# A graph-network kernel: another order of the first loads, folds and gate products

**Profiler page.** One profiled execution on the slowest core, in us unless ns is written; L12 is line 12 of the kernel. 1 busy time (PEld: TensorE's weight loads), 2 busy tenths in 40 slices (PEclk: granted clock), 3 DMA queues, 4 the chain that ended last, 5 costly groups with the idle time before them and its releaser, 6 DMA issues.

```text
span 422.8 us, 6824 instructions
## 1 busy us (share of the span) xinstructions
PE 406.9 (96%) x1876; PEld 311.8 (74%) x1876; DVE 381.8 (90%) x868; ACT 352.7 (83%) x700; POOL 218.4 (52%) x241
## 2 busy tenths in 40 slices
PE   6998999999999999999999999999998999999992
PEld 6676877787868778787868777778876686867771
DVE  2679898999999999999999997899989899989896
ACT  3575779798989899898989988669898799999993
POOL 3242362619466491937558291565446655165615
PEclk9999999999999999999999999999999999999998
DMA  8564234216043151606234171123460340204002
GB/s 249 196 246 136 95 145 149 101 50 239 36 170 130 50 225 50 250 25 223 77 105 173 46 275 50 58 106 149 142 246 0 115 159 3 99 2 173 28 25 74
DMA packets 15300, 51.49 MB, mean 122 GB/s; under 512 B 1824, under 2 KB 2720, under 8 KB 11296
## 3 DMA queue, kind: packets, MB, share of 16 engines
q1 hardware_dynamic: 14400, 50.34, 33.3%
q10 hardware_dynamic: 864, 0.73, 0.5%
HBM read 46.86 MB, written 4.19 MB: 121 GB/s over the span
## 4 chain that ended last, share of the span: by engine, by line
PE 85%; DVE 7%; DMA 2%; ACT 2%; issue 2%; POOL 1%; ACTq 0%; POOLq 0%; DVEq 0%
PE p_agg L644 18%; PE p_gat L758 11%; PE p_r_nat L587 5%; PE p_z L587 5%; PE p_z L588 5%; PE p_z L589 5%; PE p_r_nat L588 5%; PE p_r_nat L589 5%; PE p_r_nat L703 4%; PE p_gat L794 3%; PE p_hn L587 2%; PE p_hn L589 2%; PE p_hn L588 2%; PE p_in L587 2%; PE p_in L589 2%; PE p_in L588 2%
## 5 line engine op out<-in xcount | busy, mean ns | idle before, releaser
L644 PE MATMUL p_agg<-edge,nat_lo 128*128 128x512 f32 x188 | 74.6, 397 | 1.2 <-issue 1.2
L644 PE MATMUL p_agg<-edge,nat_hi 128*128 128x512 f32 x188 | 73.6, 391 | 0.0
L463 POOL TENSOR_TENSOR hT_lo<-hT,hT_hi 128x512 fp32r<-128x512 f32 x32 | 43.9, 1371 | 51.9 <-ACT hT_hi L1153 51.9
L438 POOL TENSOR_TENSOR x_div<-x,inv_sum 128x512 f32<-128x512 f32 x14 | 15.5, 1107 | 89.9 <-DVE inv_sum L1750 78.5
L758 PE MATMUL p_gat<-prob,x_div 128*128 128x512 f32 x112 | 50.3, 592 | 0.0
L1732 DVE CUSTOM_DVE_ANT_0 prob<-prob,off 128x512 f32<-128x512 f32 x64 | 48.7, 769 | 1.2 <-ACT prob L1186 1.1
L1192 ACT ACTIVATE prob<-prob,neg_max 128x512 f32<-128x512 f32 x64 | 46.2, 729 | 0.0
L644 PEld LDWEIGHTS p_agg<-edge,nat_lo 128*128 128x128 f32 x188 | 35.3, 188 | 9.4 <-issue 1.9
L1123 ACT ACTIVATE agg_hi<-p_agg 128x512 fp32r<-128x512 f32 x48 | 28.9, 601 | 15.0 <-PE p_agg L644 11.4
L428 POOL TENSOR_TENSOR prod<-y,wa_mid 128x1024 f32<-128x1024 f32 x15 | 35.9, 2394 | 10.4 <-DVE y L1685 10.4
L1149 ACT ACTIVATE p_in<-p_in,cols 128x512 f32<-128x512 f32 x48 | 32.0, 666 | 11.1 <-DVE p_in L1650 11.0
(11 more groups left out here) (156 smaller groups left out, 1156.0 us busy)
## 6 DMA issues: line engine op xcount, KB each, us to landing
adjT_in<-in_adjT SPq DMA_DIRECT2D x16, 1024.0 KB, 5.6
adj_in<-in_adj SPq DMA_DIRECT2D x15, 1024.0 KB, 4.9
x_nat<-in_x SPq DMA_DIRECT2D x16, 256.0 KB, 2.6
hT<-in_xT SPq DMA_DIRECT2D x16, 256.0 KB, 2.6
x_res<-in_x SPq DMA_DIRECT2D x15, 256.0 KB, 5.1
out<-out_nat SPq DMA_DIRECT2D x15, 256.0 KB, 4.1
adj_in<-in_adj SPq DMA_DIRECT2D x4, 256.0 KB, 7.2
w_all<-in_weights ACTq DMA_DIRECT2D x2, 192.0 KB, 5.6
```

Of the source, the lines that this page charges most:

```text
L463: nc.gpsimd.tensor_tensor(hT_lo[g % RING][:, :], hT[g % RING][(k + 1) % 2][:, :], hT_hi[g % RING][:, :].bitcast(f32), ALU.subtract).then_i ...
L644: last = nc.tensor.matmul(p_agg[:, :], part[g % RING][:, s * D:(s + 1) * D], edge[g % RING][:, s, :], start=(s == 0 and part is nat_lo), s ...
```

**Timings so far.**

- median of 3 runs (lowest to highest): 424.87 us (424.28 to 425.23)
- profiled execution: 424.63 us, span 422.8 us
- TensorE (PE) busy: 406.9 us, 96% of the span
- VectorE (DVE) busy: 381.8 us, 90%
- ScalarE (ACT) busy: 352.7 us, 83%
- GpSimd (POOL) busy: 218.4 us, 52%
- chain that ended last: PE 85%, DVE 7%, DMA 2%, ACT 2%, issue 2%, POOL 1%
- TensorE's granted clock, whole span: 0.996 of full speed
- DMA, 5 to 10 us from the start: 340 GB/s, all engines busy

**Reference program.**

```python
A = (adj != 0).astype(x.dtype)
h = x
for i in range(3):
    m = jnp.einsum('bnd,de->bne', h, weight[i])
    aggr = jnp.einsum('bst,bsd->btd', A, m)
    h = _gru_cell(aggr, h, w_ih, w_hh, b_ih, b_hh)
# _gru_cell: gi = inp @ w_ih.T + b_ih; gh = h @ w_hh.T + b_hh
#   r = sigmoid(i_r + h_r); z = sigmoid(i_z + h_z); n = tanh(i_n + r * h_n)
#   return (1 - z) * n + z * h
x = _layernorm(x + h)
h = x @ W
e = leaky_relu((h @ a1)[:, :, None] + (h @ a2)[:, None, :], 0.2)
att = softmax(where(adj > 0, e, -9e15), axis=1)
x = _layernorm(x + elu(att @ h))
```

**Patch.** The transposed features of graph 0 are the first load on SyncE's queue, and the recurrent weights the first thing that ScalarE splits. TensorE's list begins with the z gate's state product and the first fold; the four tiles of the first aggregate follow in one run; the second and third fold come behind the messages of graph 0, and `fold_a` behind those of unit (1, 1). The later weights are asked for behind the first fold's eviction. The lists of ScalarE, VectorE and GpSimd are put in an order that goes with it up to unit (2, 0); from there on nothing is changed. The instructions are the same ones, but for three more spin products of 128x128 (13 + 2 in place of 12).

```diff
@@ SyncE
+            load_xT(0)
             load_x(0)
             load_first_adj(0)
-            load_xT(0)
             load_first_adj(1)
...
@@ GpSimd
+            low_xT(0)
             low_x(0)
-            low_xT(0)
             low_xT(1)
             low_x(1)
+            low_xT(2)
             low_h(0, 0)
+            low_h(1, 0)
             low_x(2)
-            low_h(1, 0)
-            low_xT(2)
...
@@ TensorE
                 last.then_inc(gat_done, 1)
 
             pe.wait_ge(made_ident, 5)
-            spin(p_z, 12)
+            spin(p_z, 13)
+            hidden_z(0, 0)
+            fold_weights(0)
+            spin(p_hn, 2)
             aggregate_first(0)
-            fold_weights(0)
+            aggregate_first(1)
+            aggregate_first(2)
+            aggregate_first(3)
             hidden_r(0, 0)
-            aggregate_first(1)
             hidden_n(0, 0)
-            aggregate_first(2)
+            message_r(0, 0)
+            message_n(0, 0)
+            message_z(0, 0)
             fold_weights(1)
-            aggregate_first(3)
-            hidden_z(0, 0)
             fold_weights(2)
-            message_r(0, 0)
-            message_z(0, 0)
-            message_n(0, 0)
+            hidden_n(1, 0)
+            aggregate(1, 0)
+            hidden_r(1, 0)
+            turn_h(0, 0)
             hidden_z(1, 0)
-            hidden_n(1, 0)
-            hidden_r(1, 0)
-            aggregate(1, 0)
-            fold_a()
-            turn_h(0, 0)
             message_r(1, 0)
             message_n(1, 0)
             message_z(1, 0)
             hidden_n(0, 1)
             aggregate(0, 1)
+            hidden_z(0, 1)
             hidden_r(0, 1)
-            hidden_z(0, 1)
             turn_h(1, 0)
             message_r(0, 1)
             message_n(0, 1)
             message_z(0, 1)
             aggregate(1, 1)
+            hidden_r(1, 1)
+            hidden_z(1, 1)
             hidden_n(1, 1)
-            hidden_z(1, 1)
-            hidden_r(1, 1)
+            message_r(1, 1)
+            turn_h(0, 1)
             message_z(1, 1)
-            turn_h(0, 1)
             message_n(1, 1)
-            message_r(1, 1)
+            fold_a()
             aggregate(0, 2)
             hidden_r(0, 2)
             hidden_n(0, 2)
...
@@ ScalarE
-            high_x(0)
             high_whh()
             high_xT(0)
+            high_x(0)
+            fold_high(0)
             load_later_weights()
-            fold_high(0)
-            gate_hn(0, 0)
             agg_part(0, 0)
-            fold_high(1)
             high_x(1)
             high_xT(1)
+            gate_hn(0, 0)
             gate_r(0, 0)
+            gate_n(0, 0)
             gate_z(0, 0)
+            fold_high(1)
             fold_high(2)
-            gate_n(0, 0)
+            high_xT(2)
             gate_hn(1, 0)
             agg_part(1, 0)
+            high_h(0, 0)
             high_nat(0, 0)
-            high_h(0, 0)
             gate_r(1, 0)
-            keep_wa()
-            high_x(2)
             gate_z(1, 0)
             gate_n(1, 0)
-            gate_hn(0, 1)
+            high_x(2)
             agg_part(0, 1)
             high_h(1, 0)
+            gate_hn(0, 1)
             high_nat(1, 0)
             gate_r(0, 1)
-            high_xT(2)
+            gate_n(0, 1)
             gate_z(0, 1)
-            gate_n(0, 1)
             agg_part(1, 1)
+            gate_hn(1, 1)
+            gate_r(1, 1)
+            high_nat(0, 1)
+            high_x(3)
             high_h(0, 1)
-            high_nat(0, 1)
-            gate_hn(1, 1)
+            keep_wa()
             gate_z(1, 1)
-            gate_r(1, 1)
+            gate_n(1, 1)
+            high_xT(3)
             agg_part(0, 2)
-            gate_n(1, 1)
             gate_hn(0, 2)
             gate_r(0, 2)
-            high_x(3)
-            high_xT(3)
...
@@ VectorE
             make_first_edge(3)
             combine_rows()
             agg_part(0, 0)
-            fold_low(1)
             make_t1(0, 0)
             make_t2(0, 0)
             make_edge(1)
             make_d(0, 0)
             make_e(0, 0)
-            fold_low(2)
+            fold_low(1)
             make_h(0, 0)
             agg_part(1, 0)
             low_nat(0, 0)
@@ -1923,11 +1923,12 @@
             make_e(0, 1)
             agg_part(1, 1)
             make_h(0, 1)
-            center_wa()
+            make_edge(2)
+            fold_low(2)
             low_nat(0, 1)
-            make_edge(2)
             make_t1(1, 1)
             make_t2(1, 1)
+            center_wa()
             agg_part(0, 2)
             make_d(1, 1)
             make_e(1, 1)
@@ -1937,12 +1938,12 @@
             make_edge(3)
             make_d(0, 2)
             agg_part(2, 0)
-            low_nat(1, 1)
             make_e(0, 2)
             make_h(0, 2)
+            low_nat(1, 1)
             make_t1(2, 0)
+            make_t2(2, 0)
             add_x(0)
-            make_t2(2, 0)
             node_stats(0, 0)
             make_d(2, 0)
             moments(0, 0)
```

More of the change, by code:

```diff
@@ L845, in _ @@
             aggregate(2, 0)
+            hidden_r(2, 0)
             turn_h(1, 1)
-            hidden_r(2, 0)
             hidden_n(2, 0)
             message_r(2, 0)
+            message_n(2, 0)
             hidden_z(2, 0)
-            message_n(2, 0)
             turn_h3(0)
@@ L1236, in keep_wa @@
                 nc.scalar.activation(w_mid[:, 0:D], p_gat[:, 2 * D:3 * D], ACT.Identity).then_inc(w_mid_made, 1)
-            high_x(0)
             high_whh()
             high_xT(0)
+            high_x(0)
+            fold_high(0)
             load_later_weights()
-            fold_high(0)
-            gate_hn(0, 0)
             agg_part(0, 0)
-            fold_high(1)
             high_x(1)
             high_xT(1)
+            gate_hn(0, 0)
             gate_r(0, 0)
+            gate_n(0, 0)
             gate_z(0, 0)
+            fold_high(1)
             fold_high(2)
-            gate_n(0, 0)
+            high_xT(2)
             gate_hn(1, 0)
             agg_part(1, 0)
+            high_h(0, 0)
             high_nat(0, 0)
-            high_h(0, 0)
             gate_r(1, 0)
-            keep_wa()
-            high_x(2)
             gate_z(1, 0)
             gate_n(1, 0)
-            gate_hn(0, 1)
+            high_x(2)
             agg_part(0, 1)
             high_h(1, 0)
+            gate_hn(0, 1)
             high_nat(1, 0)
             gate_r(0, 1)
-            high_xT(2)
+            gate_n(0, 1)
             gate_z(0, 1)
-            gate_n(0, 1)
             agg_part(1, 1)
+            gate_hn(1, 1)
+            gate_r(1, 1)
+            high_nat(0, 1)
+            high_x(3)
             high_h(0, 1)
-            high_nat(0, 1)
-            gate_hn(1, 1)
+            keep_wa()
             gate_z(1, 1)
-            gate_r(1, 1)
+            gate_n(1, 1)
+            high_xT(3)
             agg_part(0, 2)
-            gate_n(1, 1)
             gate_hn(0, 2)
             gate_r(0, 2)
-            high_x(3)
-            high_xT(3)
-            high_h(1, 1)
+            gate_z(0, 2)
             gate_n(0, 2)
             agg_part(2, 0)
+            high_h(1, 1)
             high_nat(1, 1)
-            gate_z(0, 2)
             gate_hn(2, 0)
             gate_r(2, 0)
+            gate_z(2, 0)
             gate_n(2, 0)
-            gate_z(2, 0)
             agg_part(1, 2)
```

**Predicted.** TensorE was taken to bound the kernel, so waits removed ahead of 70 us count in full: 0.5 + 0.40 + 1.24 = 2.1 us, giving 422.8 us, range 421.6 to 424.6.

**Effect.** Change in run time: -0.64%.

| | before | after |
|---|---|---|
| median (lowest to highest) | 424.88 us (424.28 to 426.48, 6 runs) | 422.12 us (421.79 to 422.84, 6 runs) |
| ratio, 95% interval | | 0.9936 (0.9924 to 0.9948) |
| profiled execution's span | 422.8 us | 420.0 us |
| TensorE busy | 406.9 us | 406.7 us |

The account below looks back on a forecast made before the run.

Parts of the forecast that it names:

- TensorE bounds the kernel, and what is won ahead of 70 us reaches the end: TensorE, 70 to 260 us: busy for all 190.00 us; gains before it reach the end, at most about 3.5 us.
- The opening: Start of TensorE's list: aggregating in one run, other folds behind the messages, starts the first state sooner; 0.5 us net.
- the wait of unit (1,0) for agg_lo: TensorE at 23.25 us: the 0.40 us wait goes, agg_lo being made under a gate product and a transposition.
- should still start near 9.1 us: First fold: weights asked for as before, so its 1.12 us wait mostly stays; the gate product fills about 0.7 us.
- The spin products at 0.44 us each: Start of TensorE's list: three more spin products cost 0.44 us each, by 5.25 us for twelve.
- The wait of 1.24 us ahead of the aggregate of unit (0,2): TensorE at 40.08 us: the 1.24 us goes, as the centring that nat_lo stood behind on VectorE moves behind it.
- the strongest way to a slower kernel: Graph 0's third layer: centring (2.9 us) ahead of agg_lo opens a larger gap; graph 1's adjacency later; 425.9 us; slower 0.11.

**Why the prediction was right, and where not.**

Main cause, stated outright: the change takes about 2.8 us of waits off TensorE in its first 40 us, in two parts of similar size, and TensorE, full from 70 to 260 us, carries the lead to the end. The new opening, run with the attention's fold and centring put back, took 423.83 us, 1.10 us under the kernel before. The changed order from unit (1,1) on, run with the old opening, took 423.65 us, 1.32 us under it. The two sum to 2.4 of the 2.76 us. They share the new gate order of unit (1,1), so the split is not exact. The forecast was 422.8 us, between 421.6 and 424.6 us; measured were 422.12 us. In what follows unit (0,1) is graph 0 in its second layer.

- **TensorE bounds the kernel, and what is won ahead of 70 us reaches the end: right.** The lead is 2.82 us at the aggregate of unit (0,2), 2.87 us at graph 13's attention and 2.8 us in the span.
- **The opening was put at 0.5 us and the wait of unit (1,0) for agg_lo, the low part of its aggregate, at 0.40 us: the 0.5 us was mis-sized.** The trace has 1.49 us for the two together at the n gate's state product of unit (0,1), so 1.09 us in place of 0.5 us. The premise that failed is that the first fold "should still start near 9.1 us", so that its wait "will mostly stay". It started at 7.99 us. In traces with the old order of loads it started at 8.02, 8.62 and 9.14 us, with the first messages at 15.08, 15.68 and 15.05 us: an earlier fold did not bring earlier messages. What held the old opening was the transposed features, third in the queue, and their low part from GpSimd. The r gate's state product needs that low part and started 0.15 us behind its end in each of these traces, at 9.61, 9.95 and 10.55 us, and three of the four aggregate tiles stood behind it in TensorE's list. In the new order the product that needs it starts at 7.22 us, the aggregate runs in one piece from 9.00 us, and the first messages start at 13.05 us.
- **Which parts of the opening count.** Putting the transposed features back to third place, with all else changed, cost 4.85 us (426.97 us). Putting them first in the kernel before, with the splits but without TensorE's new list, gave nothing (424.82 us): the first aggregate's tile, at the head of the old list, then waited for its mask until 8.76 us in place of 7.32 us. Asking for the later weights early again cost nothing (421.98 us), though the description of the change names it.
- **The spin products at 0.44 us each: too dear for the two behind the fold.** They held TensorE for 0.37 us together (8.63 to 9.00 us). At the head of the list the price is that of one execution: the same twelve took 5.25, 5.24, 4.83 and 4.36 us in the four traces that start with twelve, and the thirteen of the changed kernel 5.10 us. What the thirteenth costs cannot be read from that.
- **The wait of 1.24 us ahead of the aggregate of unit (0,2) goes because the centring of the attention weights moves behind nat_lo, the low part of the state that the aggregate reads: right in size, incomplete in reason.** The changed order from unit (1,1) on measured 1.32 us. But the centring moved alone gave 424.49 us, a ratio of 0.9996 (0.9978 to 1.0013): it then stood ahead of agg_lo, and 0.68 us came back before the next messages. That is the gap that the prediction named as the strongest way to a slower kernel, the centring ahead of agg_lo, at a quarter of the 2.9 us it put there. It does not open in the changed kernel, since the r gate of unit (1,1) goes first and lets the centring start in time: it starts at 38.18 us there, and agg_lo behind it waits only for ScalarE. The run that measured 1.32 us changed the rest of the lists up to unit (2,0) with it, so the gate order was not tested by itself. And the wait at that place was less the centring's own work than a collision: its 128x128 subtractions took 1.60 us beside GpSimd's split of the state and 0.48 us without it. With the centring left in its old place but clear of that split, the wait was 0.20 us. To be clear of the split was not enough, though: from the n gate's state product of unit (0,1) to the messages of unit (0,2) TensorE took 18.49 us in that run and 18.47 us in the kernel before, as the low part of the state and agg_lo came late in turn. In the changed kernel that stretch takes 17.82 us, with 0.59 us of `fold_a` in it.

On the collision: the Trainium skill, "SBUF — State Buffer", section "Who interferes with whom", states that a VectorE instruction in its two-port mode, or one with two SBUF inputs against a GpSimd instruction that reads SBUF, contends with GpSimd for one port pair, and that whichever issues first blocks the other fully. This trace agrees that one of the two stands still: the split began at 37.26 us and ran 1.29 us, and the first of the two subtractions, started at 37.23 us, ended at 38.63 us, just behind the split's end at 38.55 us; the second then took 0.27 us. The recorded starts are 0.03 us apart, too close to tell which issued first.

**What to carry to other kernels.**

On an engine that is full for most of the span, add up the waits ahead of the full stretch; they are what can be won, and here they came through undiminished. A helper moved out of one wait stands ahead of something else: look for what then waits behind it, and what it waits for itself, because here the move paid only once the gates ahead of it were put in another order as well. When a load order and an instruction list are changed together, one without the other may bring nothing or lose, as in the two runs here, so judge them as one. And follow a wait that shrinks up to the next common point: a gain at one instruction can be gone a few instructions later.

**What the runs showed of the hardware.**

- The clock fell after waits of 3.71 and 1.88 us. In the changed kernel with the transposed features third, TensorE waited 3.71 us and its granted clock went from 1.00 to 0.50 (2.4 to 1.2 GHz), back at 1.00 from 16 us on, with a fold of 1.48 us in place of 0.81 us. In one execution of the kernel before with the new order of loads alone the wait was 1.88 us, and the clock fell too, to 0.50 from 10 to 13 us, after TensorE was at work again. The 0.48 us wait of the changed kernel left it at 1.00, and so did waits of 1.17, 0.74 and 1.02 us in the first 11 us of the kernel with the centring moved alone. The Trainium skill, "TensorE: Matmul & The Clock Gate", section "What's actually happening", says that the throttled state is the default and that activity releases it; the rows agree in that the clock came back both times while TensorE was at work. Why it fell at 10 us, with TensorE already working, no run shows.
- The spin products start slow, and change pace at another time in each execution. A 128x128 matmul of theirs took 0.42 us at first and 0.28 us later; the change came at 6.4 us in the kernel before, at 5.6 us in the changed one and at 4.4 us in the one with the centring moved alone. The granted clock reads 1.00 in these rows at both paces.
- VectorE was held up beside GpSimd at the start as well. The low part of the recurrent weights (128x384, both inputs in SBUF) took 1.39 us in the kernel before, beside GpSimd's split of the features (5.03 us, 1.27 us long), and 0.56 us in the changed one, ahead of GpSimd's first split.
- The same load lands at different times in different executions. With the old order of loads the first fold, which waits for its weights, started at 8.02, 8.62 and 9.14 us in three kernels with the same opening, so a wait of about 1 us in one profile of the opening is no fixed property of the kernel.
